# Moving tokens to their experts: one-hot matmuls replaced by indirect DMA scatters, and the shared network split around the experts

**Profile.** One profiled execution on the slowest core, in us unless ns is written; L12 is line 12 of the kernel. 1 busy time (PEld: TensorE's weight loads), 2 busy tenths in 40 slices (PEclk: granted clock), 3 DMA queues, 4 the chain that ended last, 5 costly groups with the idle time before them and its releaser, 6 DMA issues.

```text
span 582.9 us, 9841 instructions
## 1 busy us (share of the span) xinstructions
PE 483.8 (83%) x3261; PEld 320.5 (55%) x3268; DVE 363.0 (62%) x1107; ACT 270.5 (46%) x678; POOL 149.6 (26%) x225
## 2 busy tenths in 40 slices
PE   3788899988479999998815899999999977878885
PEld 2454566655238546764404657767767754645553
DVE  4788999999649802326408665365365387388872
ACT  2475788886325313321001456356366354235552
POOL 0000000011150007507760143333333343213221
PEclk9988999999978999998975889999999998989995
DMA  9980000000410506953461000000000000000000
GB/s 209 313 186 3 1 3 1 2 1 2 115 35 2 174 1 186 291 164 91 99 89 11 1 1 2 1 1 1 1 1 2 1 1 1 1 1 19 9 19 27
DMA packets 28369, 30.14 MB, mean 52 GB/s; under 512 B 4673, under 2 KB 26402, under 8 KB 28066
## 3 DMA queue, kind: packets, MB, share of 16 engines
q1 hardware_dynamic: 25554, 24.74, 15.2%
q0 software_dynamic: 1536, 4.20, 3.8%
q10 hardware_dynamic: 1232, 0.60, 0.4%
HBM read 26.38 MB, written 3.15 MB: 51 GB/s over the span
## 4 chain that ended last, share of the span: by engine, by line
PE 56%; DVE 19%; issue 12%; ACT 6%; POOL 4%; DMA 2%; ACTq 0%; DVEq 0%; POOLq 0%
PE bank L818 5%; PE bank L763 5%; PE bank L845 5%; PE bank L867 4%; DVE work L1416 4%; PE bank L833 4%; PE bank L857 4%; PE bank L777 3%; PE bank L935 3%; DVE work L1423 2%; PE bank L588 2%; PE bank L599 2%; PE bank L795 2%; PE bank L608 2%; PE bank L891 2%
## 5 line engine op out<-in xcount | busy, mean ns | idle before, releaser
L1202 ACT ACTIVATE work<-bank,nmx 128x256 f32<-128x256 f32 x128 | 58.9, 472 | 56.4 <-DVE nmx L1661 56.3
L1905 POOL TENSOR_SCALAR work<-work,R 128x256 f32<-128x256 f32 x128 | 58.9, 479 | 92.2 <-DVE R L1673 92.2
L1416 DVE CUSTOM_DVE_ANT_0 work<-bank,Nw 128x256 f32<-128x256 f32 x128 | 46.6, 420 | 10.6 <-PE bank L574 10.5
L1661 DVE TENSOR_REDUCE nmx<-bank 128x2 f32<-128x512 f32 x64 | 41.3, 686 | 11.1 <-PE bank L845 10.6
L845 PE MATMUL bank<-work 64*128 64x256 f32 x256 | 43.7, 419 | 3.1 <-ACT work L1202 3.0
L857 PE MATMUL bank<-arena,kvb 128*64 128x256 f32 x256 | 36.1, 402 | 7.3 <-DVE arena L1652 7.2
L1058 ACT ACTIVATE bank<-bank 128x512 f32<-128x512 f32 x64 | 34.9, 595 | 10.4 <-PE bank L574 10.4
L1896 POOL DMA_INDIRECT arena<-eout,idx x32 | 31.6, 989 | 30.8 <-DMA eout<-work 21.5
L833 PE MATMUL bank<-ident,work 128*128 128x128 f32 x256 | 35.4, 284 | 2.0 <-POOL work L1905 1.8
L1423 DVE TENSOR_SCALAR work<-work,M 128x256 f32<-128x256 f32 x128 | 36.3, 347 | 0.0
L1065 ACT ACTIVATE work<-bank 128x512 f32<-128x512 f32 x64 | 34.8, 601 | 2.7 <-PE bank L588 2.7
(11 more groups left out here) (220 smaller groups left out, 970.8 us busy)
## 6 DMA issues: line engine op xcount, KB each, us to landing
work<-in_wg SPq DMA_DIRECT2D x16, 176.0 KB, 3.6
work<-in_wu SPq DMA_DIRECT2D x16, 176.0 KB, 4.3
work<-in_wd SPq DMA_DIRECT2D x16, 176.0 KB
arena<-in_wq SPq DMA_DIRECT2D x1, 2048.0 KB, 11.4
arena<-in_woT SPq DMA_DIRECT2D x1, 2048.0 KB, 19.4
eout<-work SPq DMA_DIRECT2D x16, 128.0 KB, 3.5
arena<-in_kcqT SPq DMA_DIRECT2D x1, 1536.0 KB, 20.2
arena<-in_w13T SPq DMA_DIRECT2D x1, 1408.0 KB, 7.9
```

Source lines behind the costliest of these rows:

```text
L1202: act.activation(E2[:, j % 2, t, h, :], bank[h][:, t * S:(t + 1) * S], ACT.Exp, bias=nmx[:, j % 2, h, t:t + 1], accum_out=S2[:, j % 2, h, ...
L1416: dve.tensor_tensor_reduce(L[:, i % 4, t, :], bank[XB[i % 4]][:, t * S:(t + 1) * S], maskN[:, g, t, :], 1.0, -3.4e38, ALU.add, ALU.max, M[ ...
L1661: dve.tensor_reduce(nmx[:, j % 2, h, :], bank[h][:, :].rearrange("p (t s) -> p t s", t=TB), AX_X, ALU.max, negate=True).then_inc(mx_ready, 1)
L1905: pool.tensor_scalar(E2[:, j % 2, t, h, :], E2[:, j % 2, t, h, :], R2[:, j % 2, h, t:t + 1], 1.0, ALU.mult, ALU.mult).then_inc(en2_ready, 1)
```

**Timings so far.**

| what | value |
|---|---|
| time, median of 3 runs | 581.77 us (579.84 to 585.95) |
| the profiled execution | 584.74 us, span 582.9 us |
| busy: PE / DVE / ACT / POOL | 483.8 / 363.0 / 270.5 / 149.6 us |
| expert ranks and `keep` known, `disp` begins on DVE (timeline) | 178.4 us |
| `disp` built on DVE (timeline) | 19.4 us, to 197.7 us |
| dispatch matmuls, L763 | 194.1 to 221.9 us |
| expert matmuls, L777 to L795 | 222.5 to about 259 us |
| gathers, L1896, first and last start | 262.5 and 303.2 us |
| last `combine` instruction, L1594, starts | 328.4 us |
| first attention scores, L845 | 327.9 us |
| attention, sequence by sequence | 328 to 381, to 429, to 475 us, then to about 520 us |

**Computes.**

```
def _L0_ffn_ref(hidden_states, gate_w, w_gate, w_up, w_down, sw_gate, sw_up, sw_down):
    E, K, I = (16, 4, 176); IS = 352; CAP = 128            # T = 1024 tokens, h = 256
    scores = softmax(x @ gate_w.T)
    topk_w, topk_i = top_k(scores, K)                      # four experts for each token
    ...
    slot = where(rank < CAP, rank, CAP)                    # each expert takes its first 128 tokens
    buf = full((E, CAP + 1), T).at[se, slot].set(tok)[:, :CAP]
    xg = xpad[buf]                                         # dispatch: rows of x by expert and slot
    gact = silu(einsum('ech,ehi->eci', xg, w_gate))
    mid = gact * einsum('ech,ehi->eci', xg, w_up)
    eout = einsum('eci,eih->ech', mid, w_down) * wbuf[..., None]
    y = zeros((T + 1, h)).at[buf.reshape(-1)].add(eout.reshape(-1, h))[:T]
    shared = silu(x @ sw_gate) * (x @ sw_up) @ sw_down
    return y + shared
```

**Modification.** The one-hot matrix, its matmuls and the fp16 parts go. The normalised rows are kept in `xall`. GpSimd scatters them with 32 indirect DMAs to a DRAM buffer `xrows` (zeroed early; choices without a slot go to rows of their own behind it). When all have landed, SyncE loads `xrows` back in two halves of 1 MB, TensorE transposes them for a pair of experts at a time, and ScalarE copies them to `xgT`. The first half of the shared network (tokens 0 to 511) runs before the experts, the second after them. The split of `w2` moves into the expert loop. Only tiles 0 to 3 are gathered before attention; those of sequences 2 and 3 are gathered (GpSimd) and added (VectorE) one at a time in the attention loop, and ScalarE's wait for `combined` goes.

```diff
 # SyncE
+            sp.wait_ge(zero_ready, 2)
+            sp.dma_start(xrows[0:ZROW, :].rearrange("(e p) d -> p e d", p=P),
+                         xln[:, 0, :].unsqueeze(1).to_broadcast([P, E, D])).then_inc(st_z, 16)
...
+            sp.wait_ge(st_rows, 16 * NT * TOPK)
+            for i in range(2):
+                sp.dma_start(slots[:, 8 * i:8 * i + 8, :],
+                             xrows[8 * i * CAP:(8 * i + 8) * CAP, :].rearrange("(e p) d -> p e d", p=P),
+                             ).then_inc(ld_slots[i], 16)
 # TensorE
-            for g in range(4):
-                pe.wait_ge(disp_ready, (g + 1) * NT)
-                for k in range(KT):
-                    pe.wait_ge(disp_evac, max(n - 1, 0))
-                    for t in range(NT):
-                        for i, part in enumerate((xhi, xlo)):
-                            mm = pe.matmul(bank[n % 2][:, :], part[:, t, k * P:(k + 1) * P],
-                                           disp[:, t, 4 * g:4 * g + 4, :].rearrange("p e s -> p (e s)"),
-                                           start=t == 0 and i == 0, stop=t == NT - 1 and i == 1)
-                    mm.then_inc(disp_mm, 1)
+            for i in range(3):
+                shared_in(0, i)
+            shared_out(0)
+
+            def slot_transposes(p):
+                pe.wait_ge(ld_slots[p // 4], 16)
+                if p >= 2:
+                    pe.wait_ge(slot_evac, p - 1)
                 for k in range(KT):
+                    for i in range(2):
+                        c = (2 * k + i) * P
+                        mm = pe.transpose(bank[6 + p % 2][:, c:c + P], slots[:, 2 * p + i, k * P:(k + 1) * P], ident[:, :])
+                mm.then_inc(slot_mm, 1)
+
+            slot_transposes(0)
+            slot_transposes(1)
+            pe.wait_ge(shd_add, 4)
             for e in range(E + 2):
                 if e < E:
                     pe.wait_ge(ld_gu[e % NW], 32 * (e // NW + 1))
+                    pe.wait_ge(slot_evac, e // 2 + 1)
...
+                    if e % 2 == 1 and e // 2 + 2 < E // 2:
+                        slot_transposes(e // 2 + 2)
...
+            for i in range(3):
+                shared_in(1, i)
+                kv_transposes(i)
+            shared_out(1)
+            kv_transposes(B - 1)
+            pe.wait_ge(kvT_ready, 2 * B)
+            att_ln_transposes(0)
+            for j in range(AH // 2):
+                att_queries(0, j, first=True)
 # ScalarE
-            act.wait_ge(combined, 1)
 # VectorE
-            for g in range(4):
-                for t in range(NT):
-                    dve.tensor_tensor(disp[:, t, 4 * g:4 * g + 4, :], ..., ALU.is_equal).then_inc(disp_ready, 1)
...
+            dve.tensor_scalar(to_row[:, :, :], aside[:, :, :], float(ZROW), None, ALU.add).then_inc(idx_ready, 1)
...
+                if e in (4, 6, 8, 10, 12, 14):
+                    dve.wait_ge(ld_w13, 16 * 4)
+                    split_w2((e - 4) // 2)
...
+            for i in range(3):
+                shared_mid(1, i)
+            combine(0)
+            shared_add(4)
+            shared_add(5)
+            combine(1)
+            layernorm_stats(0, base, l2_veps)
+            shared_add(6)
+            shared_add(7)
+            att_ln_apply(0)
...
                     att_inverse(b, j)
+                    if j > 2 and b + 2 < B:
+                        merge(b + 2, j - 3)
 # GpSimd
+            pool.wait_ge(idx_ready, 1)
+            pool.wait_ge(st_z, 32)
+            for t in range(NT):
+                for k in range(TOPK):
+                    pool.indirect_dma_start(out=xrows[:, :],
+                                            out_offset=bass.IndirectOffsetOnAxis(ap=to_row[:, t, k:k + 1], axis=0),
+                                            in_=xall[:, t, :], in_offset=None).then_inc(st_rows, 16)
             pool.wait_ge(ld_w13, 16 * 4)
...
-            for t in range(NT):
-                if t == 6:
-                    root(1, l2_veps, l2_rstd)
+            for t in range(4):
                 for k in range(TOPK):
-                    pool.indirect_dma_start(out=gath[:, t * TOPK + k, :], ...).then_inc(g_ld[t], 16)
+                    fetch(t, k, g_ld[t])
+                if t == 2:
+                    root(1, l2_veps, l2_rstd)
...
                 for j in range(2, AH // 2):
                     normalise(b, j)
+                    if b + 2 < B:
+                        fetch_later(b + 2, j - 2)
```

More of the change, by code:

```diff
@@ L151, in build @@
         onesb = sb("onesb", [P, P], BF16)
+        xall = sb("xall", [P, NT, D])
         iotaf = sb("iotaf", [P, CAP])
-        iotah = sb("iotah", [P, CAP], F16)
-        xhi = sb("xhi", [P, NT, D], F16)
-        xlo = sb("xlo", [P, NT, D], F16)
+        partno = sb("partno", [P, 1])
+        rowno = sb("rowno", [P, NT, TOPK])
+        aside = sb("aside", [P, NT, TOPK])
+        to_row = sb("to_row", [P, NT, TOPK], U32)
         arena = sb("arena", [P, 17408])
@@ L329, in build @@
         rank_mm = sem("rank_mm")
-        disp_ready = sem("disp_ready")
-        disp_mm = sem("disp_mm")
-        disp_evac = sem("disp_evac")
+        st_rows = sem("st_rows")
+        ld_slots = [sem(f"ld_slots{i}") for i in range(2)]
+        slot_mm = sem("slot_mm")
+        slot_evac = sem("slot_evac")
         idx_ready = sem("idx_ready")
@@ L364, in build @@
         et2_dve = sem("et2_dve")
-        combined = sem("combined")
         cx_mm = sem("cx_mm")
@@ L454, in _ @@
                 load_down(e)
-            sp.wait_ge(zero_ready, 1)
+            sp.dma_start(swg[:, :, :], a["swg"].rearrange("(k p) n -> p k n", p=P)).then_inc(ld_sh, 16)
+            sp.dma_start(swu[:, :, :], a["swu"].rearrange("(k p) n -> p k n", p=P)).then_inc(ld_sh, 16)
             sp.dma_start(eout[ZROW:ZROW + 1, :], zrow[:, :]).then_inc(st_z, 16)
@@ L488, in _ @@
             sp.wait_ge(st_eout[1], 16 * (E // 2) + 16)
-            sp.wait_ge(st_z, 16)
+            sp.wait_ge(st_z, 32)
         @block.tensor
@@ L768, in _, with shared_in @@
-            pe.wait_ge(disp_evac, 8)
+            pe.wait_ge(ld_sh, 32)
+            def shared_in(c, i):
+                n = 3 * c + i
+                m = min(P, IS - i * P)
+                pe.wait_ge(shm_ready, max(n - 1, 0))
+                for wt, bk in ((swg, 0), (swu, 2)):
+                    for k in range(KT):
+                        mm = pe.matmul(bank[bk + n % 2][0:m, :], wt[:, k, i * P:i * P + m],
+                                       xlnT[:, k, c * 512:(c + 1) * 512], start=k == 0, stop=k == 1)
+                mm.then_inc(shg_mm, 1)
@@ new lines, in shared_out @@
+            def shared_out(c):
+                pe.wait_ge(shm_ready, 3 * c + 3)
+                for t in range(4):
+                    pe.wait_ge(shd_add, max(c * 4 + t - 1, 0))
+                    for i in range(3):
+                        m = min(P, IS - i * P)
+                        mm = pe.matmul(bank[4 + t % 2][:, 0:D], smid[0:m, i, t * P:(t + 1) * P], swd[0:m, i, :],
+                                       start=i == 0, stop=i == 2)
+                    mm.then_inc(shd_mm, 1)
+            for i in range(3):
+                shared_in(0, i)
@@ L880, in _ @@
             pe.wait_ge(kvr_ready, 1)
-            pe.wait_ge(ld_sh, 32)
             pe.wait_ge(exm_ready, E + 1)
             pe.wait_ge(exo_ready, E + 1)
[L884 to L889, removed]
-                        for k in range(KT):
[L891 to L911, removed]
+            for i in range(3):
[7 more added lines that the diff above has]
+                att_queries(0, j, first=True)
             trs = bank[6][:, :].bitcast(BF16)
@@ L1153, in _, with shared_silu, slot_columns, key_columns @@
                 act.activation(dst, src, ACT.Copy).then_inc(n_evac, 1)
[L1156 to L1162, removed]
+            def shared_silu(c, i):
+                n = 3 * c + i
+                m = min(P, IS - i * P)
+                act.wait_ge(shg_mm, n + 1)
+                act.wait_ge(shm_ready, n)
+                act.activation(sgs[0:m, :], bank[n % 2][0:m, :], ACT.Silu).then_inc(shs_ready, 1)
+            def slot_columns(p):
+                act.wait_ge(slot_mm, p + 1)
+                act.activation(xgT[:, :, 2 * p * CAP:(2 * p + 2) * CAP],
+                               bank[6 + p % 2][:, :].rearrange("p (k c) -> p k c", k=KT), ACT.Copy,
+                               ).then_inc(slot_evac, 1)
+            def key_columns(b):
+                act.wait_ge(kvT_mm, b + 1)
+                act.activation(keyT[:, b, :], bank[6][:, 0:S], ACT.Copy).then_inc(kvT_ready, 2)
+            for i in range(3):
+                shared_silu(0, i)
+            slot_columns(0)
+            slot_columns(1)
             for e in range(E + 2):
@@ L1168, in _ @@
                     act.activation(midr[:, e % 2, :], bank[e % 2][:, 0:IE], ACT.Silu).then_inc(exs_ready, 1)
+                    if e % 2 == 1 and e // 2 + 2 < E // 2:
+                        slot_columns(e // 2 + 2)
                 if e >= 2:
```

(124 more changed lines are left out.)

35 lines of the change are left out of this document (8 added, 27 removed).

**Estimate beforehand.** Dispatch matmuls (194 to 222 us) and waits behind the experts (260 to 328) were taken to matter. Experts start 12 us later and run 4 longer, 37 gained behind: attention 19 earlier, less 5, net 14 from 581.8: 568 us, range 556 to 584.

**Outcome.** Change in run time: +1.3%.

The changed kernel takes 591.99 us (median of 10 runs, 589.17 to 594.62) against 584.70 us before (10 runs): ratio 1.0131, 95% interval 1.0098 to 1.0164. It is slower by 1.3%, where 568 us, range 556 to 584, had been forecast (counted from 581.8 us, the median of the first three runs before). The profiled executions have spans of 582.9 and 588.5 us; the table splits the difference of 5.6 us by the start of stages in the two traces.

What follows compares the result with a forecast made beforehand.

Steps and rivals of the forecast that it cites:

- the overlap: Before the experts: half of the shared matmuls, 18 us, fill PE from 194 to about 212 us, then PE idles some 20 us.
- The chain that the prediction counted as the one that ends last: Before the experts: row numbers at 181.5 us, scatters end at 222.5, landing, reload, first transposes; experts start near 234.5, 12 us later.
- the forecast gain of 14: Whole kernel: net 14 us faster than 581.8 us, giving 568 us.
- The 2 us put down for TensorE's clock after an idle time: Before the experts: PE idles some 20 us, so its clock may fall, an estimated 2 us more.
- the prediction had allowed 4 us behind its end: Landing of the scatters: may take another 4 us after the 32 scatters end at about 222.5 us.
- The rival that the prediction named for the other side: Scatters cost 2 us rather than 1.28, experts 23 us later, about 591 us; slower by over 1% was given 0.15.
- Behind the experts: From experts' end to attention: only tiles 0 and 1 needed, about 32 us where it was 69, a gain of 37.
- the 5 us that the prediction gave back: In attention: 16 additions of 0.49 us on VectorE and 16 gathers of 1.28 us on GpSimd are new; 5 us lost.
- The experts: Expert stage: transposes and the w2 split lengthen it by about 4 us, ending near 277 us instead of 259.

**Why the prediction was wrong.**

**The main cause.** While GpSimd issued the 32 scatters at one per 1.28 us, TensorE's semaphore signals reached the other engines up to 25 us late. The last step of the attention folding, ScalarE's copy into `Nw`, was over at 194 us before the change and at 225.4 us after it; the first half of the shared network, the loads of the last block's weights with the reload of the scattered rows behind them, and so the experts, all waited for it. With the scatters left out (and the experts' rows loaded from the input, so that no token is dispatched) the kernel took 554.5 us; with the same loads and the scatters running beside them, 591.4 us, as the changed kernel's 592.0. In the traces 36.7 of the 37 us between them lie ahead of the experts' first matmul, though nothing there waited for the scatters' data. Waiting for the scattered rows on top cost nothing measurable (592.0 against 591.4 us).

**The step that failed** is the overlap: half of the shared network was to "fill PE from 194 to about 212" beside the scatters, which took for granted that everything ahead of 194 us, and its hand-overs from TensorE, would run as before. TensorE stood idle from 199.6 to 225.4 us instead, and that half ran from 225.4 to 245 us. The chain that the prediction counted as the one that ends last, 32 issues, landing, reload and first transposes, to 234.5 us, was right in kind and too long: the row numbers came at 177.9 us instead of 181.5, the issue rate was 1.28 us as said, and the last scatter started at 218.2 us. In a kernel with the same scatters spaced out, where this chain does end last, landing took 2.4 us from the start of the last scatter, the reload 5.3 and the transposes and copies 2.0. From these an estimate for the changed kernel without late signals is 218.2 + 2.4 + 5.3 + 2.0 = 228 us. The measured start was 246.3 us. These 18 us are more than the forecast gain of 14. The 2 us put down for TensorE's clock after an idle time were right: the first 24 matmuls of the shared network took 12.7 us at a granted clock of 0.83 and, in the kernel without scatters, 10.6 us at 1.00.

On the landing the Trainium skill, page "DMA: Bandwidth & Descriptors", section "Anatomy of one DMA — SWDGE (gpsimd) path", gives a fixed 2.0 us and the bytes at 436 GB/s; for the 128 KB of one scatter that is, by estimate, 2.3 us. The trace of the kernel with spaced scatters agrees, with 2.43 us from the start of the last scatter to its landing; the prediction had allowed 4 us behind its end.

**Not the scatters' own price.** The rival that the prediction named for the other side, scatters at 2 us each and 591 us, met the time by luck and not the cause: they cost 1.28 us.

**Nor a lock between GpSimd and VectorE.** The Trainium skill, page "SBUF — State Buffer", section "SBUF: two separate sides", names on the engines' side only the port pair that these two share as a place where one blocks the other, and says that TensorE and ScalarE never wait for it. The trace does not contradict it, but shows another cost: VectorE was idle for 52 us in the stretch of the scatters, the scatters kept their 1.28 us throughout, and signals of TensorE were late all the same.

**Behind the experts** the mechanism was right: from the end of the experts to the first scores 36.9 us instead of 68.6, a gain of 31.7 us where 37 was forecast; attention no longer waits for the last sixteen gathers. Part of the missing 5 us may be the same effect, which was not tested: the first twelve gathers there follow each other at 1.25 to 1.5 us, and VectorE's second addition of shared output starts at 305.0 us, some 3.5 us after its matmuls.

**In attention** the 5 us that the prediction gave back for 16 gathers and 16 additions were mis-sized: 10.9 us. The sum counted VectorE's additions as work, and not that each waits for a row whose gather GpSimd issues, behind its normalisation, less than one step of 5 us earlier and which lands some 3.5 us after that. With the additions one step later and nothing else changed the kernel took 583.9 us, 8 us less, and the 11.3 us of such waits in the first two sequences were gone. That is as fast as the kernel before (ratio 0.9997, 0.9954 to 1.0039), and not faster.

**The experts** took 2.6 us longer for the transposes and the split of `w2`, where 4 was forecast.

Taken together, 592.0 less the estimated 18 us of late signals and the measured 8 us of waits would be 566 us, against 568 forecast. That the two would add was not tried, and the closeness is partly luck: the chain to the experts was forecast 6 us too long, the gain behind them 5 us too large.

**What to carry to other kernels.**

A dense run of indirect DMAs is not free for the engines beside it, even where nothing waits for its data: look in the trace at every wait on TensorE during the run, and compare the end of the matmul with the start of what it releases. At one per 1.28 us the signals were late by up to 25 us; at one per 2.24 us, with a GpSimd addition between them, they were on time. So put other GpSimd work between the DMAs, or keep TensorE's hand-overs out of the stretch. The first pays only where nothing waits for the end of the run: here the spacing delayed the experts to 258.8 us, and the kernel took 598.5 us. The second was not tried. And a gather that is consumed in a pipeline is issued at least one full step before its use: placing the use one step later was worth 8 us here.

**What the runs showed of the hardware that was not expected.**

TensorE's semaphore signals began to fall behind about when the fifth scatter, at a spacing of 1.28 us, was issued (183.8 us): of four ScalarE copies that come 0.86 us apart without scatters, the third and fourth, at 184.2 and 185.7 us, were 0.3 and 1.0 us late. They fell further behind until the run ended: the copies started 10.0 us after their matmuls at 201 us, 20.5 us at 217 us and 22.8 us or more at 222 us; 3 to 6 us after the last scatter had ended all had arrived. Signals towards TensorE were on time (0.14 us), and so, during the gathers of the kernel before, was one from ScalarE to VectorE (0.03 us). It does not matter whether ScalarE or VectorE waits for TensorE: with the copies moved to VectorE they were as late, and the kernel took 592.2 us. With half of the scatters it ended at 204 us; with a spacing of 2.24 us it did not arise.

The kernel before has it too, in its run of 32 gathers. The row of the shared network's ScalarE instructions, groups by line of the kernel before:

```profile
L1250 ACT ACTIVATE work<-bank 128x512 f32<-128x512 f32 (+1 forms) x6 | 3.6, 596 | 40.2 <-remote 30.7 <-PE bank L891 9.5
```

30.7 us of its waits have no releaser that the profile knows, and one of them ends at 305.7 us, 17.4 us after its matmuls. VectorE's stream went on only behind that copy, and TensorE idled from 293.2 to 312.4 us. So part of the 68.6 us that the kernel before spent between experts and attention went to this effect too, and part of the 31.7 us gained there may have come from having only 16 gathers. That is argued from the trace, and not tested.

Open stays what holds the signals: the runs separate dense from spaced DMAs and sender from receiver, but not whether the DMAs' own semaphore signals, their descriptors or their data stand in the way. As the profile models the ends of matmuls, it cannot tell either whether the signal is late or the completion in PSUM that it reports. At which spacing between 1.28 and 2.24 us it begins was not tried.
